# A fused state space and mixture-of-experts kernel: routing weights put in at the scatter, gathered rows summed six at a time

## What was changed

The routing weights' roots `sw` are made from `wn` (ScalarE's root, then one correcting step on VectorE). ScalarE writes each tile of rows, times its root, to one of six buffers `XW`, and the scatter reads that buffer: 6 tiles after the first quarter of the dt work, 4 after each of the next three, and 3 in each step of block 0. The four last shared adds on GpSimd go ahead of the scatters. In the last block GpSimd gathers all six rows of a tile into one of three buffers. Even tiles are summed on VectorE by one reduction over the six and an add; odd tiles on TensorE by seven matmuls with the identity, which ScalarE copies back to `XN`. Tiles 14, 13 and 15 come behind the loop.

```diff
+WEIGHED = (6, 10, 14, 18)
+SUMS_V = {6: 0, 10: 2, 14: 4, 18: 6, 22: 8, 26: 10, 31: 12}
+SUMS_P = {8: 1, 12: 3, 16: 5, 20: 7, 25: 9, 29: 11}
 # GpSimd
+                pool.wait_ge(weighed, n + 1)
                 pool.indirect_dma_start(xg_d, bass.IndirectOffsetOnAxis(ap=slot[:, k, t:t + 1].bitcast(u32), axis=0),
-                                        XN[:, t, :], None).then_inc(scattered, 16)
+                                        XW[:, n % NW, :], None).then_inc(s_sc[n % NW], 16)
...
             for t in range(TT):
+                if t >= 3 and t % 2:
+                    pool.wait_ge(sums_v, (t - 3) // 2 + 1)
+                elif t >= 3:
+                    pool.wait_ge(sums_p, (t - 3) // 2 + 1)
                 for k in range(TOPK):
-                    pool.wait_ge(comb, at_least_0(n - RING + 1))
-                    pool.indirect_dma_start(row(n), None, yg_d,
+                    pool.indirect_dma_start(gathered[t % 3][:, k * D:(k + 1) * D], None, yg_d,
 # ScalarE
+            def weigh(first, last):
+                for n in range(first, min(last, TT * TOPK)):
+                    k, t = n // TT, n % TT
+                    if n == 0:
+                        act.wait_ge(sw_ready, 1)
+                    if n >= NW:
+                        act.wait_ge(s_sc[n % NW], 16 * (n // NW))
+                    nc.scalar.activation(XW[:, n % NW, :], XN[:, t, :], ACT.Copy, scale=sw[:, t, k:k + 1])\
+                        .then_inc(weighed, 1)
...
+                weigh(WEIGHED[q - 1] if q else 0, WEIGHED[q])
...
+                    if isinstance(it, int) and it < PRE:
+                        weigh(WEIGHED[3] + 3 * s, WEIGHED[3] + 3 * s + 3)
+                    if isinstance(it, int) and it == BLK - 1 and s - 1 in SUMS_P:
+                        sum_back(SUMS_P[s - 1])
 # VectorE
-            def combine(n):
-                t, k = n // TOPK, n % TOPK
-                dve.wait_ge(s_g[n % RING], 16 * (n // RING + 1))
-                V.scalar_tensor_tensor(XN[:, t, :], row(n), wn[:, t, k:k + 1], XN[:, t, :], ALU.mult, ALU.add)\
-                    .then_inc(comb, 1)
+            def sum_rows(t):
+                dve.wait_ge(s_g[t % 3], 16 * TOPK * (t // 3 + 1))
+                V.tensor_reduce(part_sum, gathered[t % 3].rearrange("p (k d) -> p d k", k=TOPK), AX.X, ALU.add)\
+                    .then_inc(reduced, 1)
+                dve.wait_ge(reduced, t // 2 + 1)
+                V.tensor_tensor(XN[:, t, :], part_sum, XN[:, t, :], ALU.add).then_inc(sums_v, 1)
 # TensorE, in step s behind the rows of y and ahead of bcast_g for step s + 4
+                    if isinstance(it, int) and it == BLK - 1 and s in SUMS_P:
+                        sum_rows(SUMS_P[s])
+            def sum_rows(t):
+                pe.wait_ge(s_g[t % 3], 16 * TOPK * (t // 3 + 1))
+                mm(ps[:, 6, 0:D], ident[:, :], XN[:, t, :], start=True, stop=False)
+                for k in range(TOPK):
+                    ins = mm(ps[:, 6, 0:D], ident[:, :], gathered[t % 3][:, k * D:(k + 1) * D], start=False, stop=(k == TOPK - 1))
+                ins.then_inc(sums_p, 1)
```

More of the change, by code:

```diff
@@ L40 @@
 LATE = (BLK - 1) * SL + 7
-COMB = 9
+NW = 6
+WEIGHED = (6, 10, 14, 18)
+SUMS_V = {6: 0, 10: 2, 14: 4, 18: 6, 22: 8, 26: 10, 31: 12}
+SUMS_P = {8: 1, 12: 3, 16: 5, 20: 7, 25: 9, 29: 11}
 MPI = 15
@@ L55 @@
 ROWS = PARTS * 2 * SUB
-RING = 12
 def state_space_and_experts(nc, x, xprojT, dtT, vecs, A_l, outT, gateT, gbias, w_up, w_down, w_exp, out):
@@ L86, in state_space_and_experts @@
         wn = sb("wn", [P, TT, TOPK])
+        sw = sb("sw", [P, TT, TOPK])
         slot = sb("slot", [P, TOPK, TT], i32)
@@ L151, in state_space_and_experts @@
         onesb = H[:, 15, 576:640].bitcast(bf16)
+        XW = YO[:, 0:NW // 2, :, :].rearrange("p a u d -> p (a u) d")
+        gathered = [WE[:, :, :, :].rearrange("p a u n -> p (a u n)")[:, 0:TOPK * D],
+                    WE[:, :, :, :].rearrange("p a u n -> p (a u n)")[:, TOPK * D:2 * TOPK * D],
+                    XG[:, :, :, :].rearrange("p a u d -> p (a u d)")[:, 0:TOPK * D]]
+        part_sum = RL[:, :, :].rearrange("p u t -> p (u t)")
         st6 = sb("st6", [P, TT, 6])
@@ L198, in state_space_and_experts @@
         slots_ready = sem("slots_ready")
-        scattered = sem("scattered")
+        w_ready = sem("w_ready")
+        w_root = sem("w_root")
+        sw_ready = sem("sw_ready")
+        weighed = sem("weighed")
+        s_sc = [sem(f"rows_scattered{b}") for b in range(NW)]
+        reduced = sem("reduced")
+        sums_v = sem("sums_v")
+        sums_p = sem("sums_p")
+        sums_back = sem("sums_back")
         chain = sem("chain")
@@ L223, in state_space_and_experts @@
         fin_free = sem("fin_free")
-        comb = sem("comb")
         out_ready = sem("out_ready")
@@ L237, in state_space_and_experts @@
         s_yT = sem("yT_loaded")
-        s_g = [sem(f"rows_gathered{b}") for b in range(RING)]
+        s_g = [sem(f"rows_gathered{b}") for b in range(3)]
         s_os = [sem(f"out_stored{b}") for b in range(2)]
-        def row(n):
-            return WE[:, n % RING // 4, n % 4 // 2, n % 2 * D:(n % 2 + 1) * D]
         def at_least_0(value):
@@ L485, in _ @@
                 body(it, False)
-            sp.wait_ge(scattered, 16 * TT * TOPK)
+            for b in range(NW):
+                sp.wait_ge(s_sc[b], 16 * TT * TOPK // NW)
             load_inputs(0, 0)
@@ L560, in _, with scatter @@
             pool.wait_ge(sel_ready, 4 * PARTS)
-            def scatter(k, t):
+            def scatter(n):
+                k, t = n // TT, n % TT
+                pool.wait_ge(weighed, n + 1)
                 pool.indirect_dma_start(xg_d, bass.IndirectOffsetOnAxis(ap=slot[:, k, t:t + 1].bitcast(u32), axis=0),
-                                        XN[:, t, :], None).then_inc(scattered, 16)
+                                        XW[:, n % NW, :], None).then_inc(s_sc[n % NW], 16)
             def body(it):
@@ L584, in add_shared @@
                     nc.gpsimd.tensor_tensor(X[:, t, :], shared_out[t % 2], X[:, t, :], ALU.add).then_inc(sh_ready, 1)
-            add_shared(0, TT - 4)
+            add_shared(0, TT)
             pool.wait_ge(slots_ready, 1)
             pool.wait_ge(zeros_stored, 16 * ((NXT + 7) // 8 + 4))
[L590 to L594, removed]
+            for n in range(TT * TOPK):
+                scatter(n)
             for it in range(PRE):
@@ L603, in _ @@
             pool.wait_ge(s_we[NPAIR % MBUF], 32 * (NPAIR // MBUF + 1))
+            for par in range(len(s_mx)):
+                pool.wait_ge(s_mx[par], 16 * len(range(par, NPAIR + MBUF - 1, MBUF)))
             for t in range(TT):
+                if t >= 3 and t % 2:
+                    pool.wait_ge(sums_v, (t - 3) // 2 + 1)
+                elif t >= 3:
+                    pool.wait_ge(sums_p, (t - 3) // 2 + 1)
                 for k in range(TOPK):
-                    n = t * TOPK + k
-                    pool.wait_ge(comb, at_least_0(n - RING + 1))
-                    pool.indirect_dma_start(row(n), None, yg_d,
+                    pool.indirect_dma_start(gathered[t % 3][:, k * D:(k + 1) * D], None, yg_d,
                                             bass.IndirectOffsetOnAxis(ap=slot[:, k, t:t + 1].bitcast(u32), axis=0))\
-                        .then_inc(s_g[n % RING], 16)
+                        .then_inc(s_g[t % 3], 16)
         @block.scalar
@@ L649, in shared_steps @@
                         nc.scalar.copy(shared_out[t % 2], ps[:, s % 2, 0:D]).then_inc(sh_copied, 1)
+            def weigh(first, last):
+                for n in range(first, min(last, TT * TOPK)):
+                    k, t = n // TT, n % TT
+                    if n == 0:
[4 more added lines that the diff above has]
+                        .then_inc(weighed, 1)
             shared_steps(0, SH_CUT[1])
+            act.wait_ge(w_ready, 1)
+            nc.scalar.activation(sw[:, :, :], wn[:, :, :], ACT.Sqrt).then_inc(w_root, 1)
             for q in range(4):
@@ L674, in decay, with sum_back @@
                 nc.scalar.activation(a_tile(c), a_tile(c), ACT.Exp, scale=Acur[:, b, pair:pair + 1]).then_inc(a_ready, 1)
+            def sum_back(t):
+                act.wait_ge(sums_p, t // 2 + 1)
+                nc.scalar.copy(XN[:, t, :], ps[:, 6, 0:D]).then_inc(sums_back, 1)
             def evac_group(F, par):
@@ L724, in _ @@
             evac_group(BLK * 4 - 1, 1)
+            for t in (13, 15):
+                sum_back(t)
         @block.vector
@@ L849, in _ @@
             link(V.tensor_scalar(wsum, wsum, SCALE, None, ALU.mult))
-            link(V.tensor_tensor(wn[:, :, :], wn[:, :, :], wsum.unsqueeze(2).broadcast_to((P, TT, TOPK)), ALU.mult))
+            V.tensor_tensor(wn[:, :, :], wn[:, :, :], wsum.unsqueeze(2).broadcast_to((P, TT, TOPK)), ALU.mult)\
+                .then_inc(w_ready, 1)
             for q in range(4):
@@ L887, in _ @@
                 .then_inc(slots_ready, 1)
+            dve.wait_ge(w_ready, 1)
```

(47 more changed lines are left out.)

## What the kernel has to compute

```python
xn = layernorm(x)                                   # 2048 rows of 256
# state space branch, on xn:
#   h = exp(dt * A) * h + dt * b * xt;  y = sum(h * c);  (y + xn * D) @ out_proj.T
# expert branch, on xn:
shared = relu2(x2d @ w_up_shared) @ w_down_shared
route_w = _route(x2d, gate_w, gate_bias)            # 6 of 64 experts a row, sum 2.5
h = einsum('th,ehi->tei', x2d, w1_experts)
a = relu2(h) * route_w[:, :, None]                  # relu2(r) = relu(r) ** 2
routed = einsum('tei,eih->th', a, w2_experts)
out = x + state_space(xn) + shared + routed
```

## The kernel as it stood

| | before |
|---|---|
| time, median of 3 (lowest, highest) | 1137.87 us (1135.93, 1203.48) |
| the profiled execution: time, span | 1137.97 us, 1136.1 us |
| VectorE busy | 928.9 us (82%) |
| TensorE busy | 768.2 us (68%) |
| GpSimd busy | 575.5 us (51%) |
| ScalarE busy | 566.0 us (50%) |
| mean granted TensorE clock | 0.804 of full speed |

### Its profile

The page is one execution under the profiler, slowest core; times in us unless marked ns, Lnnn a source line. Parts: engine busy times, 40 slices in busy tenths (PEclk is TensorE's granted clock), DMA queues, the critical chain, the costliest instruction groups (busy, mean ns, idle before and its releaser), DMA issues. The chain is left out here.

```text
span 1136.1 us, 21513 instructions
## 1 busy us (share of the span) xinstructions
PE 768.2 (68%) x6824; PEld 482.5 (42%) x6824; DVE 928.9 (82%) x842; ACT 566.0 (50%) x847; POOL 575.5 (51%) x391
## 2 busy tenths in 40 slices
PE   1777862035559887888788798878888887433335
PEld 1734441002226554555555465545555554111124
DVE  5579976899999877887787798777788879999973
ACT  0213155523347765776676577667666765222100
POOL 4002068777027455655565455554565457577720
PEclk9689896555568998998899899889899996656568
DMA  9991016853038898989889889988898899333332
GB/s 339 340 340 40 0 56 225 280 179 110 22 85 251 255 262 217 266 261 268 232 257 263 230 259 258 274 212 258 261 259 230 250 277 276 85 105 103 97 95 97
DMA packets 190416, 232.24 MB, mean 204 GB/s; under 512 B 51169, under 2 KB 146786, under 8 KB 190050
## 3 DMA queue, kind: packets, MB, share of 16 engines
q1 hardware_dynamic: 181090, 205.61, 62.4%
q0 software_dynamic: 9216, 25.18, 7.1%
HBM read 153.52 MB, written 77.07 MB: 203 GB/s over the span
## 5 line engine op out<-in xcount | busy, mean ns | idle before, releaser
L949 DVE TENSOR_TENSOR_SCAN H<-ps,U 128x1024 f32<-128x1024 f32 x256 | 582.4, 2285 | 74.5 <-ACT ps L674 71.6
L674 ACT ACTIVATE ps<-ps,Acur 128x1024 f32<-128x1024 f32 x256 | 279.1, 1091 | 262.8 <-PE ps L1113 262.6
L577 POOL TENSOR_TENSOR U<-X,B 128x1024 f32<-128x1024 f32 x100 | 237.0, 2370 | 306.6 <-DMA X<-g_d 205.9
L1113 PE MATMUL ps<-PK,sel 24*128 24x512 bf16 x824 | 159.0, 457 | 220.4 <-DVE H L949 116.3
L1102 PE MATMUL ps<-H,CB 128*32 128x128 f32 x4096 | 244.1, 396 | 7.6 <-DVE H L949 5.7
L1102 PEld LDWEIGHTS ps<-H,CB 128*32 128x32 f32 x4096 | 147.4, 132 | 88.4 <-issue 32.1
L1113 PEld LDWEIGHTS ps<-PK,sel 24*128 24x128 bf16 x824 | 42.4, 94 | 328.0 <-issue 280.5
L1171 PE MATMUL ps<-XT,WE 128*128 128x128 f32 x720 | 106.7, 295 | 32.3 <-DMA WE<-w_exp_dram 32.1
L577 POOL TENSOR_TENSOR U<-GS,B 128x1024 f32<-128x1024 f32 x50 | 118.9, 2378 | 11.1 <-DVE H L949 7.2
L1171 PEld LDWEIGHTS ps<-XT,WE 128*128 128x128 f32 x720 | 98.6, 205 | 51.0 <-issue 35.2
L608 POOL DMA_INDIRECT WE<-yg_d,slot x96 | 93.7, 976 | 41.3 <-issue 22.8
(11 more groups left out here) (146 smaller groups left out, 651.3 us busy)
## 6 DMA issues: line engine op xcount, KB each, us to landing
X<-g_d SPq DMA_DIRECT2D x200, 256.0 KB, 5.0
WE<-w_exp_dram SPq DMA_DIRECT2D x182, 256.0 KB, 3.7
xg_d<-CB SPq DMA_DIRECT2D x23, 1024.0 KB, 11.2
XG<-xg_d SPq DMA_DIRECT2D x92, 256.0 KB, 4.9
yg_d<-YO SPq DMA_DIRECT2D x90, 256.0 KB, 5.1
PK<-pk_d SPq DMA_DIRECT2D x64, 128.0 KB, 4.5
pk_d<-GS SPq DMA_DIRECT2D x16, 256.0 KB, 3.6
X<-x_dram SPq DMA_DIRECT2D x4, 512.0 KB, 5.5
```

The source lines that it names most:

```text
L577: nc.gpsimd.tensor_tensor(U[:, c % 4, :], rows, B2[:, b * L:(b + 1) * L], ALU.mult).then_inc(u_pool, 1)
L674: nc.scalar.activation(a_tile(c), a_tile(c), ACT.Exp, scale=Acur[:, b, pair:pair + 1]).then_inc(a_ready, 1)
L949: V.tensor_tensor_scan(H[:, (s // GRP % 2) * GRP + s % GRP, :], a_tile(s), U[:, s % 4, :], 0.0, ALU.mult, ALU.add).then_inc(scan_done, 1)
L1113: return mm(ps[:, bank, :], sel[32 * g:32 * g + ROWS, c % SUB, :], PK[32 * g:32 * g + ROWS, c // SUB % NPK, :], start=True, stop=True)
```

## On the chip

The edit cost 0.64% of the run time.

The change made the kernel a little slower: 1145.62 us (median, 1141.88 to 1154.36) against 1139.36 us for the kernel before in the same series, a ratio of 1.0064, 95% interval 1.0040 to 1.0089, which is about 7 us. Timed once more on another occasion it gave 1145.07 us and 1.0052 (1.0027 to 1.0076), 6 us. The forecast was 1137 us, no change.

What follows compares the result with a forecast made beforehand. VectorE was taken to bound both stretches touched, block 0 and the last block. The terms -46 + 16 + 16 + 3 + 2 + 7 + 1 gave -1 us: 1137 us, range 1118 to 1157.

Steps and rivals of the forecast that it cites:

- start, up to the first scan: Ahead of block 0: roots on VectorE and weighing between the dt quarters add 1 to 2 us, summed as +1.
- block 0: In block 0: ScalarE falls behind by 0.7 us a step for 26 steps, some 7 us of late decays.
- last block: In the last block: 46.3 us of weighted adds removed; 16 us VectorE sums, 16 stall, 3 first gathered tiles added.
- tail: Behind the last block's loop: one sum stands before the last adds, 2 us.
- Roots and weighing ahead of block 0: Ahead of block 0: roots on VectorE and weighing between the dt quarters cost 1 to 2 us.
- A reduction: Last block, VectorE: a reduction of 128x1536 takes 1.8 us, from 1.22 us for 128x1024.
- The 3 us put down for the first gathered tiles: Last block: the first tiles are asked for before six gathers can be issued, some 3 us.
- VectorE's waits for TensorE's sums: Last block: sums ahead of g's spread make TensorE take 5.9 us against 3.4; 2.6 us stall each, 16 in all.
- one price for a matmul: Last block, TensorE: each sum is seven matmuls at 0.52 us apiece, 3.6 us.
- The pace: Block 0: a scatter leaves every 1.3 us, so three take 4.0 us against a 3.32 us step.
- the lead of ten: Block 0: ScalarE's weighing starts about ten us ahead, then falls behind by 0.7 us a step.
- Blocks 1 to 6: The six blocks between block 0 and the last are not touched; no term in the sum.

## Review

### Why the prediction was wrong

The main cause: what the change gains by taking the weighted adds out of the last block (about 12 us there) it loses ahead of the experts and in the tail. Weighing the rows before the scatter delays the first scan by about 7 us and stretches block 0 by 3.5 us, and TensorE's sums and the late last tiles lengthen the tail by 6.4 us. With the front half alone (weighed rows, the old adds) the kernel was 9 us slower (ratio 1.0077), with the back half alone (plain rows, the new sums) 10 us faster (0.9910), and the whole came out 6 to 7 us slower (1.0052 and 1.0064). The forecast was -1 us. Its plan was right, gain behind and loss in front; two of its terms were far too small:

| term, us | forecast | measured, two traces |
|---|---|---|
| start, up to the first scan | +1 | +6.7, +8.4 |
| block 0 | +7 | +3.5, +2.8 |
| last block | -11 | -14.0, -10.0 |
| tail | +2 | +6.4, +6.4 |

- **Roots and weighing ahead of block 0 were put at 1 to 2 us.** This is the step that failed. It priced the instructions and not their place: VectorE waited 7.0 us for ScalarE's root ahead of its first dt steps, because ScalarE was in the shared expert until 155.5 us, and did afterwards what it had done behind that wait before. From the last routing step to VectorE's first step on ScalarE's result it went from 8.8 to 15.1 us, 6.3 more; in the second quarter, with the six weighed tiles (2.5 us on ScalarE) ahead of the exponential, it was 8.2 us more. The routing itself had ended 1.5 us earlier, so the first scan came 6.7 us later (8.4 in a second trace). With VectorE's five root steps moved behind the first dt steps the first scan came 3.4 us sooner (5.1 against the second trace) and the kernel took 1136.60 us, slightly less than the kernel before (0.9967, 0.9944 to 0.9991). So by the times measured, this one order of waits decides on which side the change ends, though the first scan accounts for only a part of it.
- **The tail was put at 2 us, it is 6.4 us.** Only VectorE's last sum was priced. TensorE's sum of tile 11 stood ahead of the last rows of y, which began 3.4 us later behind the last scan than before. The sum of tile 15 stood ahead of the output projection, and its rows landed 24 us behind the start of the last scan: with three buffers the last two tiles could be gathered only when the sum of tile 11 had ended. With one matmul of seven left in each of TensorE's sums the tail was 45.6 us instead of 50.0.
- **A reduction was put at 1.8 us, scaled from one whose elements lie side by side; it took 2.73 us.** The six rows lie 1 KB apart. Reading in order it took 1.74 us and the kernel 6 us less. The Trainium skill, "SBUF — State Buffer", section "Door 1: The DMA port swizzle (why `[64,N]` ≈ `[32,N]`)", says that an access that crosses to a new line of 16 bytes pays a penalty; it gives no price. The two traces agree, with 1.0 us on 1536 elements; at what step the penalty begins no run here shows.
- **The idle time between the old adds was left out, and went with them.** The 96 adds had 46.3 us of work and 8.0 us of idle time before them, and only the first was counted as gain. The 3 us put down for the first gathered tiles did not appear: VectorE waited 0.0 us for them in one trace and 1.0 in the other. These two errors cover the dearer reductions, and that the last block came out near its forecast is to that extent luck.
- **VectorE's waits for TensorE's sums were put at 16 us, 2.6 for each of six, at one price for a matmul.** In the first trace the waits behind the six sums are 3.8, 0.8, 3.8, 3.8 (in two pieces), 3.8 us and none: 16 us, with other parts. The sum of tile 1 took 5.9 us, not 3.6, at a granted clock of 0.53, while the spreads of dt and g round it took 0.6 and 0.4 us where 1.1 each was put. In a second trace of the same kernel the waits are 19 us, because the sum of tile 3 took 6.0 us at 0.54 where it had taken 3.3 at 1.00. So the 16 us were met by luck. With the six row matmuls of each sum left out the last block was 12 to 16 us shorter.
- **Block 0 was put at 7 us, it is 3.5 us.** The mechanism was as forecast: three weighed tiles a step, and ScalarE waiting 25.8 us in all for scatters to land, so that two decays came 1.3 and 2.8 us late, at 311 and 331 us. The pace was mis-sized: 98.3 + 30.4 us for 96 scatters holds the pauses ahead of block 0, while inside it one left every 1.26 us. Three then take 3.8 us, not 4.0, which is 0.5 us a step, 13 us in 26 steps, and less the lead of ten 3 us.
- **Blocks 1 to 6 were left out of the sum, rightly.** They took 605 to 612 us in all eight traces: 604.9 in the kernel before, 608.4 and 605.1 in two traces of the change, 611.7 with the front half alone and 610.1 with the back half alone. The four kernels traced on one occasion had 609 to 612, the two on another 605 and 606, whatever was changed in them. With no work of theirs changed, their differences show nothing of the change.

The measured terms of the last block give its gain in the first trace: -44 and -7 for the adds that stood in it and their idle time, +19 for six reductions (2.73 us) and adds (0.42), +16 for the waits, together -16 us against -14 measured.

Open stays why the halves alone add up to -1 us by their times where the whole has +6 to +7, and why the kernel with the roots moved fell by 9 to 11 us where its first scan accounts for 3 to 5. Part of both is the last block, which took 133 to 139 us in traces with the same work in it, as TensorE's sums met a high or a low granted clock; what decides which they meet was not tested. Also open is how the 7 us of the start divide between the two more table loads on ScalarE (1.28 us each), the roots and the weighed tiles; no run took them apart.

### What to carry to other kernels

Price a moved step by the engine it will wait for at its new place, and not by its own duration: here five small steps of 1.8 us stood behind a wait of 7 us and held up all that followed; standing three instructions later they gave about half of the delay back. Work given to an engine with time to spare still stands in that engine's order: look at what comes right behind it, above all at the end of a loop, where nothing hides it. And when fewer, larger buffers replace many small ones, ask when the last of them can be filled. Before a strided reduction is planned, scale it from a strided one.

### What the runs showed of the hardware

- A reduction on VectorE of 128x1536 f32 to 128x256 took 1.74 us when the six elements of a sum were neighbours and 2.73 us when they lay 1 KB apart.
- Seven f32 matmuls of 128x256 with the identity took 5.9 us where the granted clock was 0.53 of full speed (nearly all of it at 1.2 GHz) and 3.3 us where it was 1.00 (2.4 GHz). TensorE had been busy 5.9 of the 14 us from 970 to 984 us, a little ahead of the first, and without a gap in the 7 us before the second. The stretches of the changed kernel, with the busy time of TensorE behind the length and the granted clock third from last:

```profile
970.00:984.00 14.00, 5.86 (x58) 2.31 (x54) 12.73 (x8) 3.53 (x4) 10.65 (x12) 0.50 0.71 189
988.50:994.30 5.80, 5.80 (x16) 4.48 (x14) 2.62 (x2) 1.09 (x1) 4.58 (x5) 0.53 0.37 110
1098.00:1105.00 7.00, 7.00 (x129) 4.44 (x129) 2.58 (x2) 0.38 (x1) 5.53 (x5) 1.00 0.64 227
1105.00:1108.50 3.50, 3.29 (x18) 2.57 (x14) 1.47 (x1) 0.44 (x2) 2.88 (x3) 1.00 0.45 84
```

- Indirect DMAs of 128 rows, issued one behind another by GpSimd, left every 1.26 us in block 0 (0.96 us for one and 0.30 us to the next), scatters of the kernel before and of the changed one alike.
- ScalarE's table load for the root took 1.28 us and the root began within 0.02 us of its end. The Trainium skill, "ScalarE: Activation LUTs", section "What ACT_TABLE_LOAD costs", gives about 1283 ns for the load, which agrees, and about 2.66 us for a switch with its drain, of which this trace shows only the load:

```profile
155.48 1.28 ACT L680 ACT_TABLE_LOAD   x1
156.77 0.28 ACT L680 ACTIVATE sw<-wn 128x96 f32<-128x96 f32 x1
157.07 1.28 ACT L683 ACT_TABLE_LOAD   x1
```
